# The router's logits move behind the weighing of values and into the bank of the input transposes

## What was changed

The logits' matmuls are placed directly behind `weigh_values` and write `front[:, DC, :]` (bank `low[0]`) in place of `ring[0][:, DC, :]` (a bank of `high`). They now wait for the copy of the transposed input of batch b+2 out of that bank (`xT_done`), and the projection of queries, the next writer of the bank, waits for the logits' copy (`lg_done`). The waits on the ring's users go. ScalarE copies the logits directly behind the weighed values' copy, in place of behind the values'.

```diff
-        lg_ps = ring[0][:, DC, :]
+        lg_ps = front[:, DC, :]
...
             def project_q(b, s):
                 pe.wait_ge(xT_done, b + 1)
+                if s % 4 == 0:
+                    wait(pe, lg_done, b // 4 - 1)
...
                         pe.wait_ge(pT_done[0], B)
-                    if s % 4 == 2 and at_least(b, 6):
-                        pe.wait_ge(lg_done, (b - 2) // 4)
...
             def logits(b):
                 pe.wait_ge(x2T_done, b + 1)
-                pe.wait_ge(pT_done[0], b + 4 if below(b, B - 3) else B)
-                if not below(b, B - 3):
-                    pe.wait_ge(pT_done[2], B)
+                pe.wait_ge(xT_done, min(b + 6, B))
...
                     scores(b + 1, s + 1)
                 if live(b - 1):
                     weigh_values(b - 1, s - 1)
+                if s % 4 == 2 and live(b - 3) and below(b, B):
+                    logits(b - 3)
                 if live(b):
                     probs_T(b, s, 1)
                     probs_T(b, s, 0)
...
                     outputs_back(b - 1, s - 1)
-                if s % 4 == 2 and live(b - 3) and below(b, B):
-                    logits(b - 3)
                 if live(b + 1):
                     project_v(b + 1, s + 1)
...
             def logits_out(b):
                 act.wait_ge(lgp_done, b // 4 + 1 if isinstance(b, int) else (b - 3) // 4 + 1)
-                act.wait_ge(v_done, b + 5 if below(b, B - 4) else B)
...
                 if live(b - 1):
                     outputs(b - 1, s - 1)
+                if s % 4 == 2 and live(b - 3):
+                    logits_out(b - 3)
                 if live(b):
                     probs_out(b, s, 1)
                     probs_out(b, s, 0)
...
                     values(b + 1, s + 1)
-                if s % 4 == 2 and live(b - 3):
-                    logits_out(b - 3)
                 if live(b - 2):
```

## The program it belongs to

```python
def _L0_xattn_ref(query, key, value, Wq, bq, Wk, bk, Wv, bv, rel_emb):
    q = (query @ Wq + bq).reshape(B, Lq, H, dk).transpose(0, 2, 1, 3)
    k = (key @ Wk + bk).reshape(B, Lk, H, dk).transpose(0, 2, 1, 3)
    v = (value @ Wv + bv).reshape(B, Lk, H, dk).transpose(0, 2, 1, 3)
    scores = jnp.einsum('bhqd,bhkd->bhqk', q, k) / jnp.sqrt(jnp.float32(dk))
    scores = scores + rel_emb[:, rel_idx][None]
    attn = jax.nn.softmax(scores, axis=-1)
    out = jnp.einsum('bhqk,bhkd->bhqd', attn, v)
...
def _L0_ffn_ref(hidden_states, gate_w, Wg, Wu, Wd, Ws_g, Ws_u, Ws_d):
    logits = jnp.einsum('bsd,ed->bse', hidden_states, gate_w)
    scores = jax.nn.softmax(logits, axis=-1).transpose(0, 2, 1)
    topk_w, topk_idx = jax.lax.top_k(scores, cap)
...
x = x + _L0_xattn_ref(_layernorm(x), ctx_1024, ctx_1024, ...)
x = x + _L0_ffn_ref(_layernorm(x), ...)
```

## The kernel as it stood

| | us |
|---|---|
| time before, median of 3 (2646.6 to 2648.17) | 2647.42 |
| the profiled execution | 2646.57 |
| its span in the trace | 2644.7 |
| TensorE matmuls busy (share of the span) | 2614.6 (99%) |
| VectorE busy | 1771.3 (67%) |
| ScalarE busy | 1508.2 (57%) |
| GpSimd busy | 1436.2 (54%) |
| matmuls of the logits (L507), first and last start | 73.2 and 994.3 |
| first and last copy of the transposed input (L588) | 12.6 and 955.6 |

### Profiler output for the unedited kernel

How to read it: one execution, slowest core, us unless ns; L and a number is a source line. 1 busy time by engine, 2 the same in 40 slices (tenths; PEclk the granted TensorE clock), 3 DMA queues, 4 the chain that set the end, 5 groups by cost and what they waited for, 6 DMA issues and landing times.

```text
span 2644.7 us, 64630 instructions
## 1 busy us (share of the span) xinstructions
PE 2614.6 (99%) x22036; PEld 2320.6 (88%) x22036; DVE 1771.3 (67%) x6667; ACT 1508.2 (57%) x3339; POOL 1436.2 (54%) x1561
## 2 busy tenths in 40 slices
PE   8999999999999999999999999999999999999998
PEld 7888888888888888888888888888888888888887
DVE  8999999999999976764444455545554555455553
ACT  7899999999999984333333333333333333333332
POOL 6777777777777740000000156666666666666664
PEclk9999999999999999999999999999999999999999
DMA  4333333333333324222222244444444444444443
GB/s 127 96 92 91 93 93 95 90 95 92 96 92 97 102 72 155 96 96 96 95 94 92 72 108 85 74 85 85 88 75 82 84 88 76 82 85 83 86 62 41
DMA packets 197403, 237.20 MB, mean 90 GB/s; under 512 B 20977, under 2 KB 167793, under 8 KB 196977
## 3 DMA queue, kind: packets, MB, share of 16 engines
q1 hardware_dynamic: 146848, 165.35, 20.2%
q0 software_dynamic: 49152, 67.14, 16.0%
q10 hardware_dynamic: 1104, 0.79, 0.1%
HBM read 130.44 MB, written 102.76 MB: 88 GB/s over the span
## 4 chain that ended last, share of the span: by engine, by line
PE 95%; DVE 3%; issue 1%; POOL 0%; DMA 0%; ACT 0%; SPq 0%; DVEq 0%; ACTq 0%
PE bank L1146 40%; PE high L1167 21%; PE high L459 8%; PE bank L435 5%; PE low L481 4%; PE low L399 4%; PE high L470 3%; PE low L413 3%; PE low L1131 2%; PE high L493 2%; DVE sc L781 1%; PE low L390 1%; PE low L424 1%; PE high L507 1%; POOL out L1090 0%
## 5 line engine op out<-in xcount | busy, mean ns | idle before, releaser
L1146 PE MATMUL bank<-xhi,whi 128*128 128x512 f32 x1536 | 605.2, 394 | 0.0
L1146 PE MATMUL bank<-xhi,wlo 128*128 128x512 f32 x1536 | 598.3, 390 | 0.0
L1146 PE MATMUL bank<-xlo,whi 128*128 128x512 f32 x1536 | 597.9, 389 | 0.0
L1090 POOL DMA_INDIRECT out<-yo,idx x256 | 422.5, 1650 | 296.5 <-DVE yo L1445 205.9
L1070 POOL DMA_INDIRECT inp<-normed_rows,idx x256 | 279.8, 1093 | 427.9 <-DVE xlo L1406 315.0
L1256 ACT ACTIVATE nbias<-bank 128x512 f32<-128x512 f32 x384 | 228.9, 596 | 439.1 <-PE bank L1146 439.1
L781 DVE CUSTOM_DVE_ANT_0 sc<-bank,nbias 128x128 f32<-128x128 f32 x2048 | 452.0, 286 | 13.5 <-PE bank L435 12.6
L1262 ACT ACTIVATE hhi<-nbias 128x512 fp32r<-128x512 f32 x384 | 242.9, 632 | 363.5 <-DVE nbias L1420 363.4
L1427 DVE TENSOR_TENSOR hlo<-nbias,hhi 128x512 fp32r<-128x512 f32 x384 | 265.9, 692 | 270.8 <-ACT hhi L1262 270.8
L1167 PE MATMUL high<-whi,hlo 128*128 128x256 f32 x1520 | 430.1, 283 | 0.0
L1167 PE MATMUL high<-wlo,hhi 128*128 128x256 f32 x1520 | 430.1, 283 | 0.0
(11 more groups left out here) (123 smaller groups left out, 4573.3 us busy)
## 6 DMA issues: line engine op xcount, KB each, us to landing
xt<-in_x SPq DMA_DIRECT2D x128, 128.0 KB, 2.2
ct<-in_ctx SPq DMA_DIRECT2D x64, 256.0 KB, 3.1
x_rows<-x SPq DMA_DIRECT2D x128, 128.0 KB, 2.7
normed_rows<-x SPq DMA_DIRECT2D x128, 128.0 KB, 1.7
normed_rows_transposed<-x2T SPq DMA_DIRECT2D x128, 128.0 KB, 1.8
inp<-normed_rows_transposed SPq DMA_DIRECT2D x32, 512.0 KB, 5.3
res<-x_rows SPq DMA_DIRECT2D x32, 512.0 KB, 4.9
out<-yo SPq DMA_DIRECT2D x32, 512.0 KB, 3.3
```

The lines of the kernel that those rows point to most:

```text
L1090: pool.indirect_dma_start(out=out_rows, in_=yo[q % 2][:, r, :], in_offset=None, out_offset=bass.IndirectOffsetOnAxis(ap=idx_e[es][:, q * R ...
L1146: last = pe.matmul(bank[:, :], w[k][ws][:, c * F + f * P:c * F + (f + 1) * P], x[s][:, c, :], start=m == 0, stop=m == len(parts) - 1)
```

## A guess before measuring

TensorE was taken to bound the attention phase, with feed-forward unchanged. A delay of 1.04 us against 0.75 today, 0.29 us more in some 31 steps, adds 9 us: forecast 2655.5 us, range 2648 to 2660.

## On the chip

The edit hardly moved the run time (+0.36%).

| | before | after |
|---|---|---|
| median of 6 runs, us | 2647.01 (2645.99 to 2648.17) | 2656.36 (2655.92 to 2657.43) |
| ratio, 95% interval | | 1.0036 [1.0025, 1.0046] |
| span of the profiled execution | 2644.7 | 2654.9 |

What follows compares the result with a forecast made beforehand.

Steps and rivals of the forecast that it cites:

- TensorE bounds the steps of the attention phase: Attention phase: TensorE's steps follow without a gap beyond short pauses, and the logits cost 0.75 us today.
- The two pauses around 32-wide weights go: TensorE around the logits: pauses of 0.17 us going in and 0.20 coming back disappear, about 0.37 us together.
- The copy comes too late and TensorE stands for it: Behind the weighing, TensorE waits until about 518.02 for ScalarE's transposed-input copy; transposes of probabilities begin 1.04 us later.
- 0.29 us in some 31 steps: Each attention step with logits: 1.04 us later against 0.75 today, so 0.29 us more, 9 us in all.
- ScalarE's copy of the logits and VectorE's later queries add little: ScalarE's logits copy fits before the probabilities' copies; VectorE's queries come later by less than TensorE; neither should add much.
- A little of the stall may be absorbed: TensorE's new wait ahead of the logits: a little of it may not reach the time; no size given.
- The strongest way to the other side: Transposed-input copy done when weighing ends: logits cost 0.38 us, not 0.75; 2636 us; faster by over 0.2% given 0.08.

## Looking back

### Why the prediction was right

**The cause.** The loss is TensorE's stand for one copy. The logits now share a PSUM bank with the input transposes, and may be written only when ScalarE has copied these out; that copy ends 0.60 us after TensorE is done with the weighing. The pause ahead of the logits' weight loads rose from 0.17 to 0.71 us and the logits' step from 7.94 to 8.29. With the copy moved one place forward on ScalarE, and nothing else, the changed kernel took 2643.97 us; with it moved one place back, 2674.87; as changed, 2656.36. The same forward move in the kernel before gave 2647.53, that is nothing (2647.41). With the logits in the new place but in their old bank, and ScalarE copying them one place earlier, the kernel took 2643.57. So the place is worth some 4 us, and the shared bank costs some 13.

**TensorE bounds the steps of the attention phase.** Right: a longer logits' step went into the time nearly whole, 28 steps with 0.353 us each gave 9.89 of the 10.2 us by which the span of the profiled executions grew (the medians differ by 9.35).

**The two pauses around 32-wide weights go.** Right, in part hidden in the changed kernel by the larger wait. With the old bank the pause ahead of the logits was gone, and the 0.20 us behind them was the one that the weighing had anyway. The Trainium skill, TensorEngine Tiling (Array Packing), section Key Properties, says that a change of tiling mode drains TensorE; the traces agree, with 0.17 us into the logits from 128-wide weights and none from 32-wide ones.

**The copy comes too late and TensorE stands for it.** Right, and this was the step that carried the sign. I had put the logits' loads 1.47 us behind the start of the weighing's; they came 1.52 behind. I had put the transposes of probabilities 1.04 us later than before; it was 1.12. The terms that were small: 0.11 us from the copy's end to the loads where I had 0.06, and 0.41 us of loads where I had 0.38.

**0.29 us in some 31 steps.** The size per step was low (0.35 measured) and the number of steps high: 29 steps paid, the first logits cost nothing, and those right behind the last scores gained 0.24 us, since no input transposes are in flight. The two errors offset each other, 9 us against 9.35 measured, so that the hit to within 1 us is partly luck.

**ScalarE's copy of the logits and VectorE's later queries add little.** Right: ScalarE waits 0.28 us for the first probabilities after the copy; VectorE waits up to 0.4 us for the queries and TensorE does not wait for VectorE because of it.

**A little of the stall may be absorbed.** It was not: ScalarE's list up to the copy is fixed to the end of TensorE's step before, and is packed from there on.

**The strongest way to the other side** was that the copy would be done when the weighing ends, with 0.37 us gained in each step and 2636 us. With the copy one place earlier, which nearly makes it so (pause 0.19 us), and with the logits back in their old bank (no pause), the kernel took 2644 us both times. So even then the figure would have been wrong by 8 us. The larger part is the logits' step itself, 0.22 us shorter with the old bank and not 0.37: the loads take 0.46 us in place of 0.38, and the logits' copy holds up the next transposes (0.95 us in place of 0.86). The smaller part is the other steps, 0.08 us longer a period, as the scores of one of them wait for VectorE's keys (7.41 us in place of 7.28). A shorter step can't be priced at full rate where VectorE waits only 8.6 us for scores in 800: with the old bank that wait was down to 0.2.

### What to carry to other kernels

Before moving work into another PSUM bank, look up when that bank's reader is done at the new place, not only whether the bank has room: the wait of a bank is as long as the reader's place in its own engine's list makes it, and 0.52 us of order on ScalarE (one row of exponentials, ahead of the copy or behind it) decided here between a loss of 9 us and a gain of 3. When a wait appears, try the order of the list that ends it before giving up the placement. And price a gain per step at full rate only while the next engine has slack.

### What the runs showed of the hardware that was not expected

VectorE's second normalisation (a tensor_scalar of 128x256 from SBUF to SBUF) took between 0.41 and 1.24 us, for the same work. It ends about 0.15 us behind the GpSimd subtraction that runs beside it. Three pairs: first the kernel before (2647 us), then the changed kernel with the logits put back into their old bank (2643.57), then that one with less VectorE work, its first statistics taken over half of the columns (2653.45). Each shows GpSimd (two subtractions of 128x512, merged) and VectorE:

```profile
533.09 2.04 POOL L325 TENSOR_TENSOR sc<-nmax,sc 128x512 f32<-128x512 f32 x2
...
534.46 0.82 DVE L745 TENSOR_SCALAR x<-x,mv,rs 128x256 f32<-128x256 f32 x1
```

```profile
530.28 2.04 POOL L325 TENSOR_TENSOR sc<-nmax,sc 128x512 f32<-128x512 f32 x2
...
531.54 0.93 DVE L743 TENSOR_SCALAR x<-x,mv,rs 128x256 f32<-128x256 f32 x1
```

```profile
529.15 2.03 POOL L325 TENSOR_TENSOR sc<-nmax,sc 128x512 f32<-128x512 f32 x2
...
530.10 1.23 DVE L743 TENSOR_SCALAR x<-x,mv,rs 128x256 f32<-128x256 f32 x1
```

GpSimd ends at 535.13, 532.32 and 531.18, VectorE at 535.28, 532.47 and 531.33: 0.15 us later each time, however early it began. Where it began within the first of the two subtractions, it ended behind that one, mostly, and took 0.41 to 0.63 us. A normalisation of the same shape that no subtraction overlaps takes 0.41 us:

```profile
L738 DVE TENSOR_SCALAR xn<-xt,mv,rs 128x256 f32<-128x256 f32 x108 | 44.7, 413 | 0.6 <-issue 0.6
```

The Trainium skill, SBUF — State Buffer, section Who interferes with whom, says that VectorE and GpSimd share a pair of SBUF ports under an exclusive lock; these rows agree with it.

The mean of this instruction between 100 and 900 us, in the same three kernels:

```profile
L745 DVE TENSOR_SCALAR x<-x,mv,rs 128x256 f32<-128x256 f32 x108 | 80.7, 748 | 0.0
```

```profile
L743 DVE TENSOR_SCALAR x<-x,mv,rs 128x256 f32<-128x256 f32 x108 | 84.9, 786 | 0.0
```

```profile
L743 DVE TENSOR_SCALAR x<-x,mv,rs 128x256 f32<-128x256 f32 x107 | 94.0, 878 | 0.0
```

With 0.14 us of work less in each batch, the normalisation grew by 0.09 us in the mean against the old-bank kernel, and by 0.15 us in the kernel before (896 in place of 748 ns): there the time won was spent in full. The trace shows how. Of about 107 normalisations in the stretch, those that ended only behind the second of the two subtractions, with 1.0 us in the mean against some 0.5 us for the others, were 55 with the old bank and 56 in the kernel before, and 78 and 79 with less VectorE work. So VectorE arrived more often in the wrong moment. This explains why less work did not help, and not the whole of the 10 and 14 us that the two kernels lost; how GpSimd's and VectorE's lists came to stand against each other in that way stays open, and no run took it apart.
